# Page offsets in bytes, ScalarE's share of the requests, row-halved new values and an earlier first score in a four-layer conditional kernel

### What is the reference?

```python
q, k, v = x @ Wq.T, x @ Wk.T, x @ Wv.T          # 32 query heads, 8 key/value heads, D = 128
q, k = rope(rmsnorm(q, q_norm_w), pos), rope(rmsnorm(k, k_norm_w), pos)
kc = k_cache[block_table].reshape(bsz, 512, HK, D)   # 16 pages of 32 keys for each sequence
vc = v_cache[block_table].reshape(bsz, 512, HK, D)
k_all, v_all = concat([kc, k]), concat([vc, v])      # 544 keys
scores = where(valid, q @ k_all.T * SCALE, -1e30)
o = softmax(scores) @ v_all
x = x + o @ Wo.T
```

### What does the change do?

1. **Offsets.** DVE multiplies the 512 page numbers in `table` by 131,072 once, at the head of the projection, and SP waits for that (`offsets_made`) where it waited for the table's DMA. A page is then addressed as bytes at an offset (`page_at`).
2. **Requests and stores.** ACT requests eight value pages for a sequence and SP eight. ACT's go out in units 0 to 5 as 1, 2, 2, 1, 1, 1 (`PAGES_AT`), with one read of the table for each unit. The output stores of the loop move from SP to ACT. SP reads the second sequence's page numbers behind the first one's key requests.
3. **New values.** `new_values` is two products of 64 rows and 256 columns. Heads 0, 1 of a group lie in one bank of `po` and heads 2, 3 in the other, and each bank holds such a half for two groups. A half's first product waits until ACT has copied the same half of the group before, not of the one two before; ACT copies by halves. At the first unit of a group PE does the scores ahead of the values.
4. **Start of the attention.** `scores(0)` moves one projection unit up, into the `pt` banks; `scores(1)` to `scores(3)` follow in the next two units, and `scores(4)` stands ahead of `values(0)`. The fifth key head is split by DVE. DVE does the last unit's add and last product in POOL's place. ACT loads the exponential's table behind the last squares.

The core of the diff:

```diff
-ACT_PAGES = 6
+ACT_PAGES = 8
+PAGE_BYTES = 4 * D * HK * PS
...
+def page_at(cache, offset, rows):
+
+    return cache.rearrange("g a b c -> (g a b c)").bitcast(U8)[bass.ds(offset, PAGE_BYTES)].rearrange("(r x) -> r x", r=rows)
...
+    BY_DVE = SPLITS + 1
+    PAIR = 2
...
-        pt = [m.psum(f"pt{i}", [P, BANK]) for i in range(2)]
+        pt_pair = m.psum("pt", [P, 2 * BANK])
+        first_ps, *ps = (a[:].rearrange("p (a k) -> p a k", a=2) for a in (pt_pair, *pair[0:2]))
...
-        po = [pair[2][:, i * BANK:(i + 1) * BANK] for i in range(2)]
+        po = pair[2][:].rearrange("p (a g h q) -> p a g h q", a=GROUP // PAIR, g=2, h=PAIR)
...
+        PAGES_AT = {0: (0,), 1: (1, 2), 2: (3, 4), 3: (5,), 4: (6,), 5: (7,)}
...
-                sp.wait_ge(ids_in, 16)
+                sp.wait_ge(offsets_made, 1)
...
+                    pages = [None, None]
+                    pages[0] = pages_of(nc, table, it * 2 + 2, 0, NPP, mybir.EngineType.SP)
                     for slot in range(2):
                         b = it * 2 + slot
-                        pages = pages_of(nc, table, b + 2, 0, NPP, mybir.EngineType.SP)
...
+                        if slot == 0:
+                            pages[1] = pages_of(nc, table, b + 3, 0, NPP, mybir.EngineType.SP)
...
-                        sp.wait_ge(o_staged, (b + 1) * (HK // GROUP) + 2)
-                        sp.dma_start(o_d[bass.ds(b, 1)].rearrange("a d x -> (a d) x"),
-                                     ost[slot][:].rearrange("p h x -> p (h x)")).then_inc(o_stored[slot], 16)
...
                 def new_values(j, group):
                     s, g = j // HK % 2, j // GROUP % 2
                     pe.wait_ge(new_kept, group + 1)
-                    pe.matmul(po[g][:], vd[s][:, g, :], pnT[g][:].rearrange("p h q -> p (h q)"), start=False,
-                              stop=True).then_inc(valued, GROUP)
+                    for half in range(GROUP // PAIR):
+                        r, heads = slice(half * PAIR * S, (half + 1) * PAIR * S), slice(half * PAIR, (half + 1) * PAIR)
+                        t = pe.matmul(o_of(j // GROUP)[:, half, :, :].rearrange("p h q -> p (h q)"), vd[s][r, g, :],
+                                      pnT[g][r, heads, :].rearrange("p h q -> p (h q)"), start=False, stop=True)
+                    t.then_inc(valued, GROUP)
...
                     if j % GROUP == 0:
-                        pe.wait_ge(o_staged, group + 1)
+                        next_scores(it, j, n, group, tail)
+                    if j % PAIR == 0:
+                        pe.wait_ge(o_staged, group * 2 + j % GROUP // PAIR + 1)
...
+                    if tail and j == P_UNROLL - 3:
+                        pe.wait_ge(padded, 3)
+                        scores(0, 0, 0)
+                    if tail and j == P_UNROLL - 2:
+                        pe.wait_ge(roped, UNITS - 1)
+                        pe.wait_ge(v_staged, UNITS - 1)
+                        scores(1, 1, 0)
+                    if tail and j == P_UNROLL - 1:
+                        pe.wait_ge(roped, UNITS)
+                        pe.wait_ge(v_staged, UNITS)
+                        scores(2, 2, 0)
+                        pe.wait_ge(maxed, 2)
+                        scores(3, 3, 0)
+                        pe.wait_ge(exped, 1)
+                        turn(0, pt[bank_of(0)])
...
-                for i in range(2):
-                    v.memset(ps[i][:, 1, KB:KA], 0.0).then_inc(padded, 1)
+                dve.wait_ge(ids_in, 16)
+                v.tensor_scalar(table[:], table[:], float(PAGE_BYTES), None, ALU.mult).then_inc(offsets_made, 1)
+                for a in (first_ps, *ps):
+                    v.memset(a[:, 1, KB:KA], 0.0).then_inc(padded, 1)
...
+                    if tail and j == P_UNROLL - 3:
+                        dve.wait_ge(roped, UNITS)
+                        v.tensor_tensor(ta[1][:], ta[1][:], tb[1][:], ALU.add).then_inc(last_added, 1)
+                        minimum(0, 0, 0)
...
+                    if tail and j == P_UNROLL - 3:
+                        act.activation(warm[:], power[:, 0:1], ACT.Exp)
...
+                def store_o(b, slot):
+
+                    act.wait_ge(o_staged, (b + 1) * (HK // PAIR) + 2)
+                    act.dma_start(o_d[bass.ds(b, 1)].rearrange("a d x -> (a d) x"),
+                                  ost[slot][:].rearrange("p h x -> p (h x)")).then_inc(o_stored[slot], 16)
...
+                    if j == HK and not tail:
+                        store_o(it * 2, 0)
...
+                    if j == UNROLL - 1 and not tail:
+                        store_o(it * 2 + 1, 1)
```

More of the change, by code:

```diff
@@ L29 @@
 I32 = mybir.dt.int32
+U8 = mybir.dt.uint8
 ALU = mybir.AluOpType
@@ L1050, in body @@
                     n, s = it * P_UNROLL + j, j % 2
-                    pool.wait_ge(roped, n + 1)
-                    g.tensor_tensor(ta[s][:], ta[s][:], tb[s][:], ALU.add).then_inc(pool_step, 1)
+                    last = tail and j == P_UNROLL - 1
+                    if not last:
+                        pool.wait_ge(roped, n + 1)
+                        g.tensor_tensor(ta[s][:], ta[s][:], tb[s][:], ALU.add).then_inc(pool_step, 1)
                     pool.wait_ge(p_reduced, n + 1)
@@ L1138, in turn_inv, with next_scores @@
                     pe.transpose(bank[:, P:2 * P], inv[:, half * P:(half + 1) * P], ident[:]).then_inc(inv_turned, 1)
+                def next_scores(it, j, n, group, tail):
+                    if not (tail and j + AHEAD >= UNROLL):
+                        pe.wait_ge(maxed, n + 3)
+                        scores(j + AHEAD, n + AHEAD, group + 1)
                 def values(j, n):
@@ L1217, in unit @@
                     values(j, n)
-                    if not (tail and j + AHEAD >= UNROLL):
-                        pe.wait_ge(maxed, n + 3)
-                        scores(j + AHEAD, n + AHEAD, group + 1)
+                    if j % GROUP:
+                        next_scores(it, j, n, group, tail)
                     if j % GROUP == GROUP - 2:
```

112 lines of the change are left out of this document (60 added, 52 removed).

### What did one profiled run look like?

One profiled execution on the slowest core, in us unless ns is written; L12 is line 12 of the kernel. 1 busy time (PEld: TensorE's weight loads), 2 busy tenths in 40 slices (PEclk: granted clock), 3 DMA queues, 4 the chain that ended last, 5 costly groups with the idle time before them and its releaser, 6 DMA issues.

```text
span 1240.5 us, 28146 instructions
## 1 busy us (share of the span) xinstructions
PE 1185.2 (96%) x8010; PEld 1038.8 (84%) x8010; DVE 833.7 (67%) x1743; ACT 680.5 (55%) x1581; POOL 742.2 (60%) x572
## 2 busy tenths in 40 slices
PE   7976999999999989999999999999999999799998
PEld 5622788888888889989998989998999998588887
DVE  7575577777777867777776877776777778722221
ACT  4154343444343477777777777777777778312121
POOL 1210699999999965565565655655555557644443
PEclk9998999999999999999999999999999999899999
DMA  9354753454535579999999999999999999767774
GB/s 340 112 203 155 215 138 88 129 138 128 139 77 145 141 208 279 279 299 286 288 289 278 294 285 289 295 289 291 291 285 304 295 297 353 222 206 219 203 221 122
DMA packets 253873, 282.61 MB, mean 228 GB/s; under 512 B 56037, under 2 KB 208613, under 8 KB 253830
## 3 DMA queue, kind: packets, MB, share of 16 engines
q1 hardware_dynamic: 244614, 257.38, 69.8%
q10 hardware_dynamic: 9216, 24.72, 6.8%
HBM read 235.74 MB, written 46.27 MB: 227 GB/s over the span
## 4 chain that ended last, share of the span: by engine, by line
POOL 29%; issue 18%; SPq 17%; PE 15%; DMA 6%; DVE 2%; ACT 2%; POOLq 1%; ACTq 0%; DVEq 0%
POOL att_k_lo L1070 11%; SPq L590 8%; POOL prj_rstd L1058 6%; POOL prj_qn L1062 5%; SPq L598 4%; DMA all_room_a<-inv_scratch 4%; POOL prj_ta L1052 4%; PE pa_pair L1146 4%; PE pa_pair L107 3%; PE pa_pair L109 3%; PE pa_pair L108 3%; POOL prj_rs L1056 2%; SPq L576 2%; POOL all_room_a L1084 2%; PE pa_pt L1127 2%
## 5 line engine op out<-in xcount | busy, mean ns | idle before, releaser
L1275 DVE CUSTOM_DVE_ANT_1 att_neg<-att_mask,pa_pair 128x576 f32<-128x576 f32 x256 | 192.8, 753 | 117.6 <-PE pa_pair L109 113.7
L1499 ACT ACTIVATE att_prob<-att_neg,att_nmax 128x544 f32<-128x544 f32 x256 | 191.4, 748 | 111.1 <-DVE att_nmax L1275 104.0
L1070 POOL TENSOR_TENSOR att_k_lo<-att_kT,att_k_hi 128x544 fp32r<-128x544 f32 x128 | 173.8, 1357 | 130.7 <-ACT att_k_hi L1525 130.7
L1070 POOL TENSOR_TENSOR att_k_lo<-all_room_a,att_k_hi 128x544 fp32r<-128x544 f32 x124 | 168.7, 1363 | 125.8 <-ACT att_k_hi L1525 125.5
L1327 DVE COPY att_pT<-pa_pt 128x512 f32<-128x512 f32 x256 | 175.9, 687 | 34.0 <-PE pa_pt L1127 34.0
L107 PE MATMUL pa_pair<-prj_wt_hi,early_xT_lo 128*128 128x512 f32 (+1 forms) x512 | 180.3, 352 | 8.4 <-DVE prj_wt_lo L1337 8.4
L108 PE MATMUL pa_pair<-prj_wt_lo,early_xT_hi 128*128 128x512 f32 (+1 forms) x512 | 174.5, 341 | 0.0
L109 PE MATMUL pa_pair<-prj_wt_hi,early_xT_hi 128*128 128x512 f32 (+1 forms) x512 | 173.0, 338 | 0.0
L107 PE MATMUL pa_pair<-att_k_hi,att_q_lo 128*128 128x288 f32 (+1 forms) x512 | 168.8, 330 | 1.0 <-POOL att_k_lo L1070 1.0
L1127 PE MATMUL pa_pt<-all_ident,att_prob 128*128 128x128 f32 x1024 | 154.0, 273 | 1.5 <-ACT att_prob L1499 1.5
L1127 PEld LDWEIGHTS pa_pt<-all_ident,att_prob 128*128 128x128 f32 x1024 | 121.4, 141 | 34.9 <-issue 23.4
(11 more groups left out here) (147 smaller groups left out, 2655.6 us busy)
## 6 DMA issues: line engine op xcount, KB each, us to landing
all_room_a<-in_k_cache_t SPq DMA_DIRECT2D x256, 128.0 KB, 3.1
att_kT<-in_k_cache_t SPq DMA_DIRECT2D x256, 128.0 KB, 3.2
all_room_b<-in_L_cond_v_cache SPq DMA_DIRECT2D x166, 128.0 KB, 3.5
att_vc<-in_L_cond_v_cache SPq DMA_DIRECT2D x160, 128.0 KB, 3.7
q_scratch<-prj_qst SPq DMA_DIRECT2D x64, 256.0 KB
o_scratch<-att_ost SPq DMA_DIRECT2D x32, 512.0 KB, 5.6
all_room_a<-o_scratch SPq DMA_DIRECT2D x32, 512.0 KB, 3.6
all_room_a<-inv_scratch SPq DMA_DIRECT2D x32, 512.0 KB, 5.4
```

Source lines behind the costliest of these rows:

```text
L1070: g.tensor_tensor(k_lo[j % SPLITS][:], kT[j // HK % 2][:, :, j % HK, :], f32(k_hi[j % SPLITS][:]), ALU.subtract).then_inc(k_split, 1)
L1275: v.tensor_tensor_reduce(halves[0], halves[1], ps[j % 2][:, :, 0:KA], 1.0, 3.0e38, ALU.add, ALU.min, nmax[j % 2][:]).then_inc(maxed, 1)
L1499: act.activation(prob[j // GROUP % 2][:, j % GROUP, :], neg[j % 2][:, 0:KEYS], ACT.Exp, bias=nmax[j % 2][:, 0:1], scale=-1.0, accum_out=to ...
```

### What were the times without the change?

| | |
|---|---|
| median of 3 runs | 1247.74 us (1242.88 to 1255.49) |
| the profiled execution | 1242.32 us, span 1240.5 us |
| granted TensorE clock, mean | 0.988 |
| first three layers | 0 to 116 us of the span |
| projection | 116 to 440 us |
| attention | 440 to 1050 us |
| output | 1050 to 1240 us |
| busy share of PE, DVE, ACT, POOL | 96%, 67%, 55%, 60% |

### Did it help?

| | before | changed |
|---|---|---|
| median, six runs each | 1245.31 us (1232.10 to 1255.49) | 1223.45 us (1219.49 to 1233.84) |
| profiled execution, its span | 1242.32 us, 1240.5 us | 1224.41 us, 1222.6 us |
| granted clock, mean | 0.988 | 0.99 |

What follows compares the result with a forecast made beforehand. In the attention PE was taken as nearly full (9.30 of 9.49 us a group), SyncE's issuing list slightly longer; 1242.3 + 6.3 - 4.7 - 3.5 - 9 - 11.5 = 1219.9, plus half of 5.4: 1223 us, range 1205 to 1247.

Steps and rivals of the forecast that it cites:

- The wait for the table: Head of the projection: DVE's weight splits wait for the table's DMA and multiplication, delaying PE; +6.3 us (5.7 to 6.7).
- The stall near 150 us: Early projection: ScalarE's 5.95 us wait for a store goes, with its lower clock; -4.7 us (0 to -4.7).
- The start of the attention: Attention's start: PE's waits for exponentials and POOL's split, 2.56, and lower clock, about 1, go; -3.5 us (0 to -5).
- the table load moves into idle time: Attention's start: ScalarE's 1.28 us exponential table load fits idle time behind the last squares; within the -3.5 us term.
- SyncE's list: Attention loop: 2.9 us a sequence off SyncE's issuing, so of PE's 12 us of waiting -9 us.
- the transfers themselves stay near their limit: Attention: reason for taking only -9 us of 12, DMA engines showing share 0.99 at 290 GB/s.
- the rival: Attention: the DMA engines are the bound, as the forecast wants 300 GB/s for 290; 1243 us, chance 0.15.
- The new values: Each group's end: two half products side by side, -0.18 us a group times 64; -11.5 us (-27 to +16).
- If they run side by side they cost 0.43: New values: columns of the paired passes cost 0.43 us a group for 0.86, plus 0.25 for changing the array's shape.
- The order at a group's start: Group's start: ScalarE's half copy fits behind four transposes (0.43) and the scores ahead (0.83); costed at nothing.
- ScalarE's requests and store: Attention: eight pages and a store on ScalarE cost nothing unless the hiding of its issuing ends.
- The rival in which ScalarE becomes the bound: Group's end: PE waits for ScalarE's copy behind its unhidden requests, 0.6 us a group; 1261 us, chance 0.07.

Runs made afterwards that it cites:

- experiment 1: Changed kernel with the multiplication of the page numbers moved behind DVE's first four weight splits; median 1226.54 us, ratio 0.9827 to before.
- experiment 5: Changed kernel without the early exponential that brings ScalarE's table load ahead; one run, 1222.84 us.
- Experiment 4: Three edits of the changed kernel: new values over all 128 rows, 1223.58 us; values ahead of scores in a group's first unit, 1247.73; part 3 undone, 1238.0.
- the values-first kernel: Changed kernel with values ahead of scores again in the first unit of a group; one run, 1247.73 us.
- SyncE's stores: Changed kernel with output stores and two value requests back on SyncE, page numbers read behind the store, byte offsets kept; one run, 1226.63 us.
- both undone: Changed kernel with page numbers for offsets, and stores, two value requests and the old read place back on SyncE; median 1241.58 us, ratio 0.9940 to before.
- page numbers: Changed kernel with page numbers instead of byte offsets, so a register instruction ahead of each key request and no multiplication; one run, 1229.83 us.
- experiment 2: Changed kernel with the multiplication behind the weight splits and SyncE's 16 second-sequence key requests moved into later projection units; 1218.30 us, ratio 0.9795 to before.

### Why was the prediction right in total?

- **The wait for the table**, +6.3: 5.8 by experiment 1, with the multiplication at 0.42 (taken at 0.5). Right. The stage table shows only +3.9, because SyncE, behind the stores of the third layer, happened to ask for the table 2.5 us after the last product of the layers and not 4.5 as in the trace before: 1.9 us sooner.
- **The stall near 150 us**, -4.7: -4.2. Right, and for the reason given, with one sharpening: the shorter requests alone (put at 2.3 of the 8.6 us of room) do not remove it. With the late start taken away it returns whole. The two terms are one: +5.8 and -5.7 cancel, and neither can be had alone.
- **The start of the attention**, -3.5: -2.3. The mechanism held in part. The wait for the exponentials is gone, but "the table load moves into idle time" failed: the load lies ahead of ScalarE's copy for the last unit but one, and PE stands 2.81 us for that (1.48 without the early load, experiment 5; 1.59 before). So the load was hardly worth anything. And PE waits 1.16 us for POOL's split, where it was 1.05. The waits were put at -2.6 and gave 0.9 us; the clock was put at 1 and gave 1.7.
- **SyncE's list**, -9: groups that stood 14.0 us above 62 x 9.30 now stand 1.6 us above 62 x 9.24, so the waits are 12.4 us less. (The prediction had 12 us of waiting, because its mean of 9.49 took in the last group, which is only 6.9 us long.) The step was right that SyncE was the longest list, and too careful: SyncE got 3.3 us of room for each sequence, not some 2.5, and nearly all of the waits went. The room is made up otherwise than forecast: the key requests gave 16 x 0.04 = 0.7 us and not 1.4, and the reads of page numbers, put at nothing, gave 1.2. The reason given for the caution ("the transfers themselves stay near their limit") failed: they went to 301 GB/s, about the 300 that the rival named, with 1.6 us of waiting left.
- **The new values**, -11.5: -3.8 (0.06 x 63). This step failed in size. "If they run side by side they cost 0.43" took a pair's time from its columns alone. The pairs do run side by side, but the second pair follows the first after 0.32 us, not 0.21. The change of shape cost what was forecast (0.25: 0.10 ahead, 0.10 and 0.05 behind). The 0.43 was 0.53 (0.32 and the second pair's 0.21), and the small difference of two nearly equal numbers, -0.18, became -0.08; the new places and order took 0.02 of that back. The Trainium skill ("TensorEngine Tiling (Array Packing)", Theoretical Speedup) gives a contraction of 64 rows up to a factor of two; here it is 0.86 / 0.53, 1.6 for the passes, and 1.1 with the change of shape counted.
- **The order at a group's start**, 0: right for the changed kernel. PE does not wait for the copy, and the cover is the one that was named. What the prediction did not say is how much hangs on it. Experiment 4 shows what the order holds off: some 0.4 us a group of ScalarE's copy, a wait that comes in with the new places, and 5.9 us in all of late value pages, more than half of which the eight pages on ScalarE bring. The two banks themselves follow a rule of the same page (Restrictions and Gotchas): different row tiles cannot use one PSUM bank at once. No run here put both halves into one bank, so that was not tried.
- **ScalarE's requests and store**, 0: no wait of PE for them with this order, and 0.23 us a sequence without it. The rival in which ScalarE becomes the bound had the right place (the end of a group) and did not happen; the values-first kernel, at 1247.73 us, is what it looks like.
- **Not in the sum**: 3.3 us less in the layers and 4.0 more in the output, which nearly cancel.

Trace against trace, the sum was 22.4 us less and the measurement is 17.9 less (1224.41 us for 1219.9). What is missing is the attention's: its terms were -20.5 and the measurement -15.9. All the rest was put at -1.9 and is -1.9, with the layers and the output in it. So the nearness of 1223 and 1223.45 is luck: 2.7 us were added because the median before lay above its profiled execution, and the changed kernel's median lies 1.0 us below its own. As a share, 2% was forecast and the ratio says 1.4%.

Do the parts support each other? In the attention's traces hardly: without part 3 it is 4.3 us shorter than before, without parts 1 and 2 10.4, and with all of them 15.9, little more than the sum of 14.7. By whole times the kernel without part 3 is 7.8 us under before, the kernel without parts 1 and 2 6.9, and the whole change 22.3, timed beside the former; but the runs of one kernel scatter by more than the difference.

### What carries over to other kernels?

When a step of an engine is split so that halves run side by side, price it by what the array does between two passes, not by columns alone, and look at what the split forces on its neighbours: here the new places of the halves came with a wait that only the reordered scores cover, and the old order costs 27.7 us where the split gains some 4. Where a start wait and an early stall stand on one queue's list, removing either alone moves the wait; shorten or reorder the list in front of the first item that someone needs (16 requests moved in between the later stores were worth 5 us). Measure a shortened list item by item: half of what the dropped register instruction had cost came back in a longer request. And read a change's stages in more than one execution before crediting or blaming code that it doesn't touch.

### What did the runs show of the hardware?

- Two 64-row products in separate banks start 7 ns apart, and the next pair follows 0.32 us later, although 256 columns of a full product follow each other after 0.22 us. The weight loads of the second pair start 0.11 us into the first pair and take 0.19 us, until 0.02 us before the pair's start; that they are the cause is likely but was not tried.
- A read of 16 page numbers on SyncE takes 0.98 us in every kernel in which it stands behind page requests, and 1.95 to 2.17 us (medians of 32) in the three in which it stands behind the output store: before, SyncE's stores, and both undone. That is another 1.2 us a sequence off SyncE's list that the prediction left in.
- A key request of SyncE takes 0.381 us (median) in each kernel with byte offsets and 0.333 us in the three with page numbers (before, page numbers, both undone), and the requests follow each other after 0.47 and 0.52 us.
- Between 455 and 1010 us the DMA engines show a share of 0.98 to 1.05 and moved 285 to 300 GB/s in these kernels, the least where PE waited most. The share did not tell that room was left: before, it was 0.98 at 287 GB/s.
- The output stage took 187 or 192 us in executions of the same kernel, with PE standing once for 6.2 us or twice for some 4 us; in the first trace of the kernel of experiment 2 it took 198.5 us, with waits of 4.20, 2.75 and 3.20 us, and 192.7 in the second.
